# A decoder with state-space layers: the chain of small products one step later, with a dense product ahead of four of them

## What was changed

The products of the preparation chain are placed later in the task: `by_state` at steps 3 and 4 in place of 2 and 3, `dt_of` at 5 and 6 in place of 4 and 5, the addition of the residual and the output product at 7 and 8 in place of 6 and 7, the second half of the convolution at 13 and 14, behind the spreads, and the second projection to z at step 0 of the next task in place of 15. ScalarE's, VectorE's and GpSimd's programs stay as they were. Ahead of each of the two `by_state` and two `dt_of` products of a task stands a product of 128 x 128 weights (the identity) with 256 columns of u. It writes into half of `psP`, and the product behind it overwrites the bank; nothing reads it.

```diff
@@ -443,10 +443,15 @@
                     if f == NF - 1:
                         ins.then_inc(s["m_rp"], 1)
 
+                def keep_busy_here(k):
+
+                    t.matmul(psP[:, 0:S // 2], env.ident[:, :], u[:, k % 3, 0, 0:S // 2], start=True, stop=True)
+
                 def by_state(k, x):
                     t.wait_ge(s["m_re"], k + 1)
                     if x:
                         t.wait_ge(s["m_be"], k + 1)
+                    keep_busy_here(k)
                     at = slice(32 * x, 32 * x + 32)
                     t.matmul(psP[:, :], sN[at, :], xr[at, :], start=True, stop=True).then_inc(s["m_cp" if x else "m_bp"], 1)
 
@@ -475,14 +481,11 @@
                 t.wait_ge(s["m_k"], 16)
                 for g, task, at in steps:
                     late, k = task + 2, task + 1
-                    if late < NK:
-                        if at in (11, 12):
-                            convolve(late, 0, 2 * at - 21)
-                        if at in (13, 14):
-                            convolve(late, 1, 2 * at - 25)
+                    if late < NK and at in (11, 12):
+                        convolve(late, 0, 2 * at - 21)
                     if at == 2 and 0 <= k < NK:
                         rows(k, 1)
-                    if at == 7 and 1 <= task <= NK:
+                    if at == 8 and 1 <= task <= NK:
                         out(task - 1, (0, 1))
 
                     if 0 <= g + 1 < NK * NP:
@@ -497,21 +500,24 @@
                             turn(late)
                         if at in (10, 11):
                             convolve(late, 0, 2 * at - 20)
-                        if at in (12, 13):
-                            convolve(late, 1, 2 * at - 24)
-                        if at in (14, 15):
-                            project_z(late, at - 14)
+                        if at in (13, 14):
+                            convolve(late, 1, 2 * at - 26)
+                            convolve(late, 1, 2 * at - 25)
+                        if at == 15:
+                            project_z(late, 0)
                     if 0 <= k < NK:
+                        if at == 0:
+                            project_z(k, 1)
                         if at == 1:
                             rows(k, 0)
-                        if at in (2, 3):
-                            by_state(k, at - 2)
-                        if at in (4, 5):
-                            dt_of(k, at - 4)
+                        if at in (3, 4):
+                            by_state(k, at - 3)
+                        if at in (5, 6):
+                            dt_of(k, at - 5)
                     if 1 <= task <= NK:
-                        if at == 6:
+                        if at == 7:
                             add_before(task - 1)
-                        if at == 7:
+                        if at == 8:
                             out(task - 1, (2, 3))
         nc.all_engine_barrier(sems_to_clear=s["numbers"])
```

## What the kernel has to compute

```python
xz = x @ Wi.T
xs, z = jnp.split(xz, 2, axis=-1)
...
u = jax.nn.silu(jnp.swapaxes(xc, 1, 2) + cb)
xdbl = u @ Wx.T
dt, Bc, Cc = jnp.split(xdbl, [DT_RANK, DT_RANK + D_STATE], axis=-1)
dt = jax.nn.softplus(dt @ Wdt.T + bdt)
A = -jnp.exp(Alog)

def step(h, inp):
    dt_t, B_t, C_t, u_t = inp
    dA = jnp.exp(dt_t[:, :, None] * A)
    h = dA * h + dt_t[:, :, None] * B_t[:, None, :] * u_t[:, :, None]
    y = jnp.einsum('bds,bs->bd', h, C_t)
    return (h, y)
...
y = jnp.swapaxes(ys, 0, 1) + u * Dp
y = y * jax.nn.silu(z)
return y @ Wo.T
```

## Baseline

| what | before |
|---|---|
| time, median of 3 runs (lowest to highest) | 3976.02 us (3967.7 to 3979.97) |
| the profiled execution's own time | 3972.38 us |
| its span | 3970.6 us |
| mean granted TensorE clock over the span | 0.826 |
| TensorE matmul busy, whole span | 3222.8 us (81%) |
| VectorE busy, whole span | 2468.2 us (62%) |
| ScalarE, GpSimd busy, whole span | 1488.0 us, 1007.4 us |
| VectorE busy from 400 to 600 us | 171.06 of 200 us |
| TensorE matmul busy from 400 to 600 us, granted clock | 165.28 of 200 us, 0.85 |
| mean of one multiplication by B (L165), of one scan (L203), on VectorE | 1218 ns, 2284 ns |

### Profiler output for the unedited kernel

How to read it: one execution, slowest core, us unless ns; L and a number is a source line. 1 busy time by engine, 2 the same in 40 slices (tenths; PEclk the granted TensorE clock), 3 DMA queues, 4 the chain that set the end, 5 groups by cost and what they waited for, 6 DMA issues and landing times. The chain is left out here.

```text
span 3970.6 us, 47098 instructions
## 1 busy us (share of the span) xinstructions
PE 3222.8 (81%) x17496; PEld 1605.0 (40%) x17496; DVE 2468.2 (62%) x3663; ACT 1488.0 (37%) x2258; POOL 1007.4 (25%) x593
## 2 busy tenths in 40 slices
PE   5788888788867799779798689798689798688797
PEld 1222222222225566444345345345345245245245
DVE  1888888888875533555655555655554764645764
ACT  3444444444423333231533222443222443223442
POOL 1666656666640000020400030400020400110300
PEclk7788888898877799889678799678799678799678
DMA  1000000000000100200000200000200000200000
GB/s 50 0 1 1 12 1 12 1 1 1 1 2 3 37 18 18 95 1 1 9 1 1 92 1 1 9 1 1 92 1 1 8 1 1 92 1 1 9 1 3
DMA packets 24804, 57.71 MB, mean 15 GB/s; under 512 B 8925, under 2 KB 14527, under 8 KB 22540
## 3 DMA queue, kind: packets, MB, share of 16 engines
q1 hardware_dynamic: 24588, 54.84, 3.9%
HBM read 50.63 MB, written 1.05 MB: 13 GB/s over the span
## 5 line engine op out<-in xcount | busy, mean ns | idle before, releaser
L238 POOL TENSOR_TENSOR mamba_states<-mamba_states,mamba_c_of_state 128x1024 f32<-128x1024 f32 x256 | 601.8, 2355 | 396.1 <-DVE mamba_states L203 396.1
L203 DVE TENSOR_TENSOR_SCAN mamba_states<-mamba_da,bank 128x1024 f32<-128x1024 f32 x256 | 584.7, 2284 | 7.9
L285 ACT ACTIVATE mamba_da<-bank 128x1022 f32<-128x1022 f32 x256 | 261.6, 1022 | 574.6 <-PE bank L392 448.1
L380 PE MATMUL bank<-mamba_dtu,mamba_selectors 32*128 32x512 f32 x1024 | 377.7, 741 | 56.0 <-DVE mamba_states L203 56.0
L165 DVE TENSOR_TENSOR bank<-bank,mamba_b_of_state 128x1024 f32<-128x1024 f32 x256 | 311.8, 1218 | 155.0 <-PE bank L380 153.8
L392 PE MATMUL bank<-mamba_dt,mamba_a_of_state 32*128 32x512 f32 x1024 | 379.1, 737 | 4.0 <-ACT mamba_da L285 4.0
L804 POOL MEMSET x3context_t_three_times<- 128x9 f32 x4 | 0.4, 107 | 783.3 <-POOLq L2309 587.5
L380 PEld LDWEIGHTS bank<-mamba_dtu,mamba_selectors 32*128 32x128 f32 x1024 | 101.9, 207 | 216.7 <-DVE mamba_states L203 112.7
L2253 DVE SCALAR_TENSOR_TENSOR sa_exp<-bank,sa_exp 128x1024 f32<-128x1024 f32 (+3 forms) x128 | 105.2, 822 | 128.4 <-PE bank L1942 128.4
L2245 DVE TENSOR_SCALAR sa_won<-bank 128x1024 f16<-128x1024 f32 x128 | 153.7, 1219 | 48.5 <-PE bank L1882 48.5
L1568 DVE TENSOR_TENSOR lt_decayed<-bank,lt_decay 128x1024 f32<-128x1024 f32 (+3 forms) x128 | 104.9, 824 | 114.4 <-PE bank L1502 114.4
(11 more groups left out here) (474 smaller groups left out, 6626.0 us busy)
## 6 DMA issues: line engine op xcount, KB each, us to landing
lt_decay<-in_lt_decay SPq DMA_DIRECT2D x4, 4096.0 KB, 16.6
gm_w<-in_gm_w SPq DMA_DIRECT2D x8, 1024.0 KB, 5.8
moe_w<-in_moe_w SPq DMA_DIRECT2D x18, 256.0 KB, 2.8
lt_wq<-in_lt_wq SPq DMA_DIRECT2D x4, 1024.0 KB, 18.6
mamba_w_x_and_taps<-in_mamba_taps SPq DMA_DIRECT2D x4, 640.0 KB, 3.9
lt_rope<-in_lt_rope SPq DMA_DIRECT2D x4, 512.0 KB, 17.7
lt_wo<-in_lt_wo SPq DMA_DIRECT2D x4, 512.0 KB, 20.5
mamba_w<-in_mamba_w SPq DMA_DIRECT2D x4, 404.0 KB, 4.3
```

Of the source, the lines that this page charges most:

```text
L203: v.tensor_tensor_scan(hs[:, g % RH, :, :].rearrange("p f s -> p (f s)"), dA[:, g % RD, :, :].rearrange("p f s -> p (f s)"), psU(g).rearra ...
L238: p.tensor_tensor(h, h, Cn[:, task % 2, None, :].broadcast_to([P, 2, S]), ALU.mult).then_inc(s["m_hc"], 1)
L285: a.activation(dA[:, i % RD, :, 1:S], psA[:, :, 1:S], ACT.Exp).then_inc(s["m_da"], 1)
L380: ins = t.matmul(psU(i)[:, j, :], sU[rows, q, :], dtu[rows, k % 2, f, :], start=True, stop=True)
```

## On the chip

Change in run time: -2.8%.

The kernel with the change takes 3862.64 us (median of 4 runs, 3856.51 to 3869.15), the kernel before beside it 3976.9 us: ratio 0.9719, 95% interval 0.9702 to 0.9735. That is 114.3 us less.

The account below looks back on a forecast made before the run. VectorE was taken to set the pace, idling 130 us for TensorE's spread; 105 counted as recovered and 25 as left gave 3,976 - 105 = 3,871 us. It predicted 3,872 us, 8 times in 10 between 3,843 and 3,930.

Parts of the forecast that it names:

- Where the time was: VectorE before the multiplication by B: 130.0 us idle between 100 and 1,090 us, some 8.7 us in each of 15 tasks.
- the full clock as a condition of the gain: TensorE's four chain steps: dense products and shorter waits keep the clock up mostly; added work costs only where TensorE is behind.
- The slower case: Clock at half: four steps hold nearly 30 us of TensorE work against VectorE's 16; some 4,000 us; slower 0.05.
- The idle time left: VectorE's wait before the multiplication by B: of 130 us, 25 counted as left and 105 as recovered.
- the forecast's sum for TensorE at the full clock: Four steps of a task: 15 to 16 us of TensorE work, about the 16 us VectorE needs for them.

## Afterwards

### Why the prediction was right, and which step of it was wrong

**Where the time was.** The forecast said that VectorE sets the pace and idles in front of the multiplication by B, waiting for TensorE's spread of dt times u, because a product of B, C or dt waits there for ScalarE's eviction. That was right. This idle time, between 100 and 1,000 us and per 16 multiplications (one task), went from 9.0 us to 0.5 us.

**The main cause.** The products `by_state` and `dt_of` (with the residual and the output product behind them) stand one step later, so TensorE does the next spreads before it waits for ScalarE, and the round trip runs beside work. With nothing but this, the kernel took 3876.34 us, 0.9736 of the kernel before (0.9702 to 0.9770), against 0.9719 (0.9702 to 0.9735) for the whole change. With the later convolution and projection to z undone, the changed kernel still took 3863.24 us, against 3862.64 us: beside the dense products they have no part that can be measured. Two things stay open. The products of B, C, dt, the residual and the output were moved together, and no run moves one of them alone. And the clock rose with the waits that went, from 0.85 to 0.93 with the later chain alone (100 to 1,000 us), so no run tells what the shorter path gave and what the higher clock.

**The step that was wrong: the full clock as a condition of the gain.** The forecast expected "the dense products and shorter waits to keep the clock up most of the time", and a slower kernel if the clock fell. The clock did rise, from 0.50 and 0.67 in the steps concerned to 1.00, but the gain does not rest on the dense products. Without them the changed kernel took 3861.17 us (0.9694 of the kernel before, against 0.9719 with them), and in a second comparison 3855.62 us against 3864.16 us with them. There the clock was 0.50 for a stretch of 4 us in the task looked at, and the two multiplications behind it did not wait. VectorE did wait longer without the dense products ahead of one small instruction of the normalisation, 20.9 against 6.5 us between 100 and 1,000 us, but the medians show no loss. Put into the old places, the dense products made the kernel slower, 4037.79 us against 3980.84 us: standing behind the wait, they can't fill it, the clock was 0.50 in both stretches looked at there, and the idle time grew by 3.6 us per task. Most of the rise in the clock comes with the waits that are gone: 0.85 before, 0.93 without the dense products, 0.96 with them.

**The rival that did not come.** The slower case priced a half clock over four steps at 10 us of idle time per task. Without the dense products the clock did fall, but for part of these steps only (0.81, 0.50 and 0.82 in three stretches of some 4 us), and the idle time was 0.3 us per task. What a half clock over all four steps would cost, no run shows.

**The size.** 105 us forecast, 114 us measured; two terms were off in opposite directions, so that part of the closeness is luck. The idle time left was taken too high: 25 us forecast, 7.4 us measured between 100 and 1,090 us. In turn a loss was missed. From the first to the last multiplication by B the waits for TensorE fell by 123.6 us, from 131.0 to 7.4 (153.8 and 25.6 us over the whole span, less 22.8 and 18.2 us ahead of the very first one). But one small VectorE instruction of the normalisation (L188) took about 13 us back: its mean went from 328 to 1144 ns (100 to 1,040 us), in 16 tasks. This stretch still became 121.1 us shorter; some 10 us of that lie outside the waits, and the runs do not break them down further than that a multiplication takes 1209 in place of 1219 ns. In the forecast's sum for TensorE at the full clock, a dense product took 0.7 us in place of 0.5 and a chain product 1.1 us in place of 1.3; the two about cancel.

### What to carry to other kernels

In an in-order queue, put a product that waits for another engine behind the independent work that the pacing engine needs next; one step of distance was by itself worth 2.6% here (0.9736) and needed no more work. A filler product behind the same wait as the real one cannot fill that wait: it delays what follows (4037.79 in place of 3980.84 us here). A low granted clock is not by itself a cost (0.50 over 4 us without a wait of VectorE behind it); look whether the pacing engine waits.

### What the runs showed of the hardware that was not expected

L188 multiplies two tiles of 128x4, both in SBUF. The timeline after shows it in one task, with GpSimd's instruction before it:

```profile
591.49 2.36 POOL L238 TENSOR_TENSOR mamba_states<-mamba_states,mamba_c_of_state 128x1024 f32<-128x1024 f32 x1 [1.08 <-DVE mamba_states L203]
...
592.51 0.21 ACT L364 ACTIVATE mamba_rstd<-mamba_log_var 128x4 f32<-128x4 f32 x1
592.75 1.11 DVE L188 SCALAR_TENSOR_TENSOR amba_minus_mean_over_std<-mamba_mean_var,mamba_rstd 128x4 f32<-128x4 f32 x1 [0.22 <-ACT mamba_rstd L364]
...
593.79 2.27 DVE L203 TENSOR_TENSOR_SCAN mamba_states<-mamba_da,bank 128x1024 f32<-128x1024 f32 x1
```

GpSimd's multiplication runs from 591.49 to 593.85. L188 starts at 592.75 and ends at 593.86, 1.11 us for an instruction that takes 0.16 us in the timeline of the kernel before, where GpSimd is idle from 667.03 to 670.13:

```profile
664.69 2.34 POOL L252 TENSOR_TENSOR mamba_dt<-mamba_before_silu 128x1024 f32<-128x1024 f32 x1
...
667.66 0.16 DVE L188 SCALAR_TENSOR_TENSOR amba_minus_mean_over_std<-mamba_mean_var,mamba_rstd 128x4 f32<-128x4 f32 x1 [0.30 <-ACT mamba_rstd L364]
...
670.13 2.35 POOL L238 TENSOR_TENSOR mamba_states<-mamba_states,mamba_c_of_state 128x1024 f32<-128x1024 f32 x1 [3.10 <-DVE mamba_states L203]
```

The changed kernel without its dense products shows both in one trace. Here L188 meets only the last 0.09 us of GpSimd's instruction, and takes 0.16 us; three tasks later, at 596.42, GpSimd's instruction still has 1.50 us to go, and L188 takes 1.51 us:

```profile
416.48 2.36 POOL L238 TENSOR_TENSOR mamba_states<-mamba_states,mamba_c_of_state 128x1024 f32<-128x1024 f32 x1 [1.09 <-DVE mamba_states L203]
418.75 0.16 DVE L188 SCALAR_TENSOR_TENSOR amba_minus_mean_over_std<-mamba_mean_var,mamba_rstd 128x4 f32<-128x4 f32 x1 [1.23 <-ACT mamba_rstd L364]
...
595.56 2.36 POOL L252 TENSOR_TENSOR mamba_dt<-mamba_before_silu 128x1024 f32<-128x1024 f32 x1
596.42 1.51 DVE L188 SCALAR_TENSOR_TENSOR amba_minus_mean_over_std<-mamba_mean_var,mamba_rstd 128x4 f32<-128x4 f32 x1 [2.13 <-ACT mamba_rstd L364]
```

It looks as if L188 can't end until GpSimd's instruction has ended: in all the traces here it takes some 0.16 us where GpSimd is idle, and otherwise, where over 0.2 us of GpSimd's instruction are left, it ends within 0.02 us of that instruction's end. The scan, with one input in PSUM, takes 2284 ns in both kernels with GpSimd running. The Trainium skill, "SBUF — State Buffer", section "Who interferes with whom", states that a VectorE instruction with two SBUF inputs contends with a GpSimd instruction that reads SBUF, and that the one that issues second is blocked; these rows agree. No run here moved L188 or GpSimd's instruction on purpose, so it is read from the traces and not tested. The old stall seems to have hidden it: GpSimd was then itself waiting for the late scan when L188 came.
